# Two attention layers and two feed-forwards on Trainium2: K's weights first in their queue, first query copies by ScalarE, normalisations on VectorE, steps reordered

## The edit

- `wk_raw` is issued first in ScalarE's DMA queue, ahead of `pos` and `dist`; the sync queue waits for it before it issues `wvt`, `wfc` and `wq_raw`.
- On VectorE `xn` of chunk 0 comes before the table look-up `hit`; on TensorE the transposes come before the first look-up product, and the second stands behind the first K projection.
- The two first `q_apart` (n = 0, 1) are made by four ScalarE copies each and no longer by four DMAs each; the rest stay DMAs.
- The normalisations that GpSimd did (chunk 1 behind FF0, chunk 0 behind WA) are done by VectorE.
- The first up-projection of FF1 stands before the last weighting of the values; for that `gated` and `full` of FF1 have a new place in SBUF.
- Places of several steps in `attention_order` are changed.

```diff
--- before.py
+++ after.py
@@ -181,7 +181,7 @@
         rden = [place(f"rden{c}", 20 * K + 2 * NF * 32 + (2 + c) * P, P) for c in range(NC)]
         kxt = place("kxt", 21 * K, NF, P)
 
-        hid_at, ring_at = ((8 * K, 15 * K), (0, 4 * K)), ((12 * K, 13 * K, 14 * K), (12 * K, 13 * K, 14 * K))
+        hid_at, ring_at = ((8 * K, 15 * K), (0, 4 * K)), ((12 * K, 13 * K, 14 * K), (21 * K, 22 * K, 14 * K))
         hid_hi = [[place(f"hid_hi{i}{b}", at, NB, CH, dt=F32R) for b, at in enumerate(hid_at[i])] for i in range(2)]
         hid_lo = [[place(f"hid_lo{i}{b}", at + 2 * K, NB, CH, dt=F32R) for b, at in enumerate(hid_at[i])] for i in range(2)]
         gated, full, gelu = ([place(f"{s}{i}", ring_at[i][k], 2, CH) for i in range(2)]
@@ -242,6 +242,7 @@
         proj_mm, upper_ready, cat_ready = sem("proj_mm"), sem("upper_ready"), sem("cat_ready")
         v_mm, v_ready, gate_mm, gate_ready = (sem(s) for s in ("v_mm", "v_ready", "gate_mm", "gate_ready"))
         k_cleared, q_cleared, v_fixed, gaps_set = (sem(s) for s in ("k_cleared", "q_cleared", "v_fixed", "gaps_set"))
+        q_apart_set = sem("q_apart_set")
         q_apart_in = [sem(f"q_apart_in{k}") for k in range(2)]
         k_apart_in = [sem(f"k_apart_in{k}") for k in range(4)]
         tops_mm, top_taken, negtop_ready, negtop_spread, negtop_mm, negtop_placed, place_in = (sem(s) for s in (
@@ -288,9 +289,6 @@
                                                op1=ALU.mult).then_inc(xn_ready, 1)
 
         TAIL = 5
-        POOL_Z = ((WA, 0),)
-        POOL_XN = ((FF0, 1), (WA, 0))
-
         FAST_TAILS = ((LA, 0), (FF1, 1))
 
         def center(dve, c):
@@ -340,7 +338,7 @@
                 moments(dve, z, c)
                 if (stage, c) in FAST_TAILS:
                     center(dve, c)
-            elif k == 2 and (stage, c) not in POOL_Z:
+            elif k == 2:
 
                 root_taken(dve, len(normed))
                 if (stage, c) in FAST_TAILS:
@@ -354,31 +352,19 @@
                                                        in1=rstd[:, t:t + 1].broadcast_to([P, D]), op0=ALU.subtract,
                                                        op1=ALU.mult).then_inc(dve_own.sem, dve_own.up())
             elif k == 3:
-                if (stage, c) not in POOL_Z and (stage, c) not in FAST_TAILS:
+                if (stage, c) not in FAST_TAILS:
                     dve.wait_ge(dve_own.sem, dve_own.count)
                     nc.vector.tensor_tensor(x[:, cols, :], x[:, cols, :], z[:, cols, :], ALU.add).then_inc(y_ready, TC)
                 if stage != FF1:
                     dve.wait_ge(y_ready, NT * stage + TC * (c + 1))
                     moments(dve, x, c)
-            elif k == 4 and stage != FF1 and (stage, c) not in POOL_XN:
+            elif k == 4 and stage != FF1:
                 apply_x(dve, c)
 
         def pool_tail(pool, stage, c, k):
 
             if k == 0 or k == 1 and stage == LA or k == 3 and stage != FF1:
                 roots(pool, c)
-            if (stage, c) in (POOL_Z if k == 0 else POOL_XN) and k in (0, 3):
-                pool.wait_ge(rstd_ready, len(rooted))
-                src, dst, done = (z, z, pool_own.sem) if k == 0 else (x, xn, xn_ready)
-                for t in tiles_of(c):
-                    step = nc.gpsimd.tensor_scalar(dst[:, t, 0:D], src[:, t, :], mean_var[:, t, 0:1], rstd[:, t:t + 1],
-                                                   ALU.subtract, ALU.mult)
-                    step.then_inc(done, pool_own.up() if k == 0 else 1)
-                if k == 0:
-
-                    pool.wait_ge(pool_own.sem, pool_own.count)
-                    cols = slice(c * TC, (c + 1) * TC)
-                    nc.gpsimd.tensor_tensor(x[:, cols, :], x[:, cols, :], z[:, cols, :], ALU.add).then_inc(y_ready, TC)
 
         def turn_pe(pe, stage, c):
 
@@ -423,11 +409,10 @@
             return order + outs[8:]
 
         def la_pe(pe):
+            pe.wait_ge(ident_in, 16)
+            turn_pe(pe, LA, 0)
             pe.wait_ge(hit_ready, 3)
             pe.matmul(ps[0:H1, 4, 0:TAB], pos[:, :], hit, start=True, stop=True)
-            pe.wait_ge(ident_in, 16)
-            turn_pe(pe, LA, 0)
-            pe.matmul(ps[0:H1, 5, 0:TAB], ones[:, :], hit, start=True, stop=True).then_inc(table_mm, 1)
 
 
             def k_times_x(t):
@@ -455,6 +440,8 @@
                         pe.wait_ge(k_ready, n - 2)
                     three(pe, ps[:, n % 3, :], (xt_hi[:, toks], xt_lo[:, toks]),
                           (wk_hi[:, span(c)], wk_lo[:, span(c)])).then_inc(k_mm, 1)
+                if t == 0:
+                    pe.matmul(ps[0:H1, 5, 0:TAB], ones[:, :], hit, start=True, stop=True).then_inc(table_mm, 1)
                 if t >= 1:
                     k_times_x(t - 1)
             k_times_x(NT - 1)
@@ -580,11 +567,11 @@
             nc.vector.memset(ones[:, :], 1.0).then_inc(hit_ready, 1)
             dve.wait_ge(x_in[0], 16)
             moments(dve, x, 0)
+            apply_x(dve, 0)
             dve.wait_ge(table_src_in, 3 * 16)
             nc.vector.tensor_copy(off_f[:, :], off_i[:, :]).then_inc(hit_ready, 1)
             dve.wait_ge(hit_ready, 2)
             nc.vector.tensor_scalar(hit, dist, off_f[:, 0:1], None, ALU.is_equal).then_inc(hit_ready, 1)
-            apply_x(dve, 0)
             dve.wait_ge(wk_hi_ready, 1)
             nc.vector.tensor_tensor(wk_lo, wk_raw, wk_hi.bitcast(F32), ALU.subtract).then_inc(wk_ready, 1)
             turn_dve(dve, LA, 0)
@@ -832,7 +819,7 @@
 
             def at(time, *step):
                 timed.append((time, len(timed), step))
-            for c, g, time in ((0, 2, -0.5), (0, 3, 0.0), (1, 0, 0.46), (1, 1, 0.66), (1, 2, 1.0), (1, 3, 1.2)):
+            for c, g, time in ((0, 2, -0.5), (0, 3, -0.12), (1, 0, 0.55), (1, 1, 0.7), (1, 2, 1.0), (1, 3, 1.2)):
                 at(time, "cat", c, KEY, g)
                 at(time + 0.08, "cat", c, QUERY, g)
             for c, time in ((0, -0.4), (1, 1.3)):
@@ -842,17 +829,18 @@
             at(0.85, "gate", 1)
             for k in range(TAIL):
                 at((0.03, 0.05, 0.13, 0.19, 0.24)[k], "tail", FF0, 1, k)
-            at(0.38, "turn", WA, 1)
+            at(0.53, "turn", WA, 1)
             for n in range(len(TURNS)):
-                r, begin = n // 2, 0.44 * n - 1.02
-                at(max(begin - 0.3, -1.1 + 0.01 * n, 0.56 if n == 4 else -2), "part", QUERY, n)
+                r, begin = n // 2, 0.44 * n - (0.92 if n == 3 else 1.02)
+                if n >= 2:
+                    at(max(begin - 0.3, -1.1 + 0.01 * n, 0.65 if n == 4 else -2), "part", QUERY, n)
                 at(max(r - 0.96, -0.7) + 0.01 * n, "part", KEY, n)
                 for u in range(QBANKS):
-                    at(begin + 0.4 * u / QBANKS, "top", n, u)
+                    at(begin + (0.32 if n == 3 else 0.4) * u / QBANKS, "top", n, u)
                 at(begin + 0.41, "negate", n)
                 at(begin + 0.42, "spread", n)
-                at(0.1 if n == 1 else begin + 0.52, "place", n)
-                at(0.115 if n == 1 else begin + 0.6, "settle", n)
+                at(0.1 if n == 1 else begin + 0.57, "place", n)
+                at(0.115 if n == 1 else begin + 0.65, "settle", n)
             for n in range(len(ROUNDS)):
                 for k, (u, p) in enumerate((u + b, 2 * h + p) for u in range(0, U, 2) for h in range(2) for b in range(2) for p in range(2)):
                     at(n + k / 16, "prob", n, u, p)
@@ -861,11 +849,11 @@
                 at(n + 1.25, "collect", n)
                 at(n + 1.4, "back", n)
             at(2.07, "late_bias")
-            at(2.5, "flat_turn", 0)
-            at(2.7, "project_out", 0)
+            at(2.74, "flat_turn", 0)
+            at(2.8, "project_out", 0)
             for k in range(TAIL):
-                at((2.72, 2.75, 2.78, 3.2, 3.25)[k], "tail", WA, 0, k)
-            at(3.65, "turn", FF1, 0)
+                at((2.84, 2.88, 2.96, 3.07, 3.18)[k], "tail", WA, 0, k)
+            at(3.5, "turn", FF1, 0)
             timed.sort()
             return [step for _, _, step in timed]
 
@@ -873,21 +861,26 @@
 
             merged = []
             for step in FF_STEPS:
-                merged += [("ff", i) + step, *others.get(step, ())]
+                if ("ff", i) + step not in order:
+                    merged.append(("ff", i) + step)
+                merged += others.get(step, ())
             return merged
 
 
-        order = [("turn", FF0, 0), ("tail", LA, 1, 0)] + feed_forward(0, {
+        order = [("turn", FF0, 0), ("tail", LA, 1, 0)]
+        order += feed_forward(0, {
             (UP, 0, 3): [("tail", LA, 1, 1)], (HIDDEN, 0, 1, 1): [("tail", LA, 1, 2)],
             (HIDDEN, 0, 1, 3): [("tail", LA, 1, 3), ("tail", LA, 1, 4)], (HIDDEN, 0, 2, 2): [("turn", FF0, 1)],
             (UP, 1, 3): [("tail", FF0, 0, 0)], (HIDDEN, 1, 1, 1): [("tail", FF0, 0, 2)],
             (HIDDEN, 1, 1, 3): [("tail", FF0, 0, 3), ("tail", FF0, 0, 4), ("clear", 0)], (HIDDEN, 1, 2, 1): [("turn", WA, 0)],
```

(30 more changed lines are left out.)

## The program it belongs to

```python
x = L0_attn_inputs                        # per core: 1024 tokens x 128, float32
for f in (L0_attn, L0_ffn, L1_attn, L1_ffn):
    x = x + layernorm(f(layernorm(x)))

def L0_attn(x):                           # 16 heads of 64, linear attention
    Q, K, V = sigmoid(x @ W_Q), sigmoid(x @ W_K), x @ W_V
    KV, k_sum = einsum('bnhk,bnhv->bhkv', K, V), K.sum(axis=1)
    out = (einsum('bnhk,bhkv->bnhv', Q, KV) / (einsum('bnhk,bhk->bnh', Q, k_sum) + 1e-8)) @ W_fc
    return layernorm(out + x) * gamma + beta

def ffn(x):                               # 128 -> 512 -> 512 -> 512 -> 128, ternary weights, scales
    h = silu(x @ w1.T * s1) * (x @ w2.T * s2)
    h = gelu(h @ h1.T * t1); h = gelu(h @ h2.T * t2)
    return h @ w3.T * s3

def L1_attn(x):                           # 16 heads of 8
    q, k, v = split(x @ Wqkv.T + bqkv)
    # each query sees the keys 0..64, 96, 128 and 192 places back (68 offsets)
    scores = q . k[n - offset] / sqrt(8) + pos_bias[offset], -inf where n < offset
    out = softmax(scores) . v[n - offset]
    return (out * sigmoid(x @ Wgate.T + bgate)) @ Wout.T + bout
```

## Where the time went without the edit

| | |
|---|---|
| time, median of 3 runs | 345.79 us (344.3 to 346.24) |
| the profiled execution's own time | 346.33 us |
| its span, slowest core | 344.5 us (the eight cores: 332.8 to 344.5) |
| busy: TensorE, VectorE, ScalarE, GpSimd | 293.6, 206.9, 157.5, 81.5 us (85%, 60%, 46%, 24%) |
| chain of waits by engine | TensorE 42%, VectorE 24%, issue 9%, GpSimd 7%, DMA 6%, ScalarE 6%, sync queue 5% |
| TensorE busy and its granted clock, 120 to 150 us | 27.98 of 30 us, 1.00 |
| the same, 150 to 165 us | 11.56 of 15 us, 0.82 |
| the same, 165 to 200 us | 27.98 of 35 us, 0.74 |
| the same, 200 to 250 us | 46.52 of 50 us, 0.99 |

### One profiled run, no edit

One profiled execution on the slowest core, in us unless ns is written; L12 is line 12 of the kernel. 1 busy time (PEld: TensorE's weight loads), 2 busy tenths in 40 slices (PEclk: granted clock), 3 DMA queues, 4 the chain that ended last, 5 costly groups with the idle time before them and its releaser, 6 DMA issues.

```text
span 344.5 us, 5252 instructions; the slowest of 8 cores (332.8 to 344.5 us)
## 1 busy us (share of the span) xinstructions
PE 293.6 (85%) x1892; PEld 233.2 (68%) x1892; DVE 206.9 (60%) x705; ACT 157.5 (46%) x250; POOL 81.5 (24%) x78
## 2 busy tenths in 40 slices
PE   0999979989769999987985799989878888989991
PEld 0499857679747777674874577878656656857781
DVE  2720200387978858848579467687675645585854
ACT  1455134530037677650324248623443557747860
POOL 2288300051140201341021602402233510020101
PEclk9999996999869999997579789999988899999997
DMA  6779810000000000014202213531990000000011
GB/s 156 193 233 270 200 28 0 3 0 2 2 0 0 1 2 0 0 20 86 40 9 37 58 24 58 112 79 30 224 198 0 2 2 0 2 1 0 3 30 30
DMA packets 41042, 18.39 MB, mean 53 GB/s; under 512 B 28868, under 2 KB 37944, under 8 KB 41016
## 3 DMA queue, kind: packets, MB, share of 16 engines
q1 hardware_dynamic: 36520, 10.90, 14.8%
q0 software_dynamic: 4208, 6.51, 7.4%
q10 hardware_dynamic: 288, 0.65, 0.8%
HBM read 12.88 MB, written 0.58 MB: 39 GB/s over the span
## 4 chain that ended last, share of the span: by engine, by line
PE 42%; DVE 24%; issue 9%; POOL 7%; DMA 6%; ACT 6%; SPq 5%; POOLq 0%; ACTq 0%; DVEq 0%
PE ps L1133 4%; DVE ps L1241 4%; DVE stats L261 3%; PE ps L91 3%; PE ps L701 3%; POOL spread L1028 3%; PE ps L702 3%; PE ps L92 3%; PE ps L93 3%; DMA wk_raw<-in_L_WK 3%; PE ps L1082 3%; PE ps L1107 2%; PE ps L1114 2%; POOL rstd L280 2%; SPq L1323 2%
## 5 line engine op out<-in xcount | busy, mean ns | idle before, releaser
L280 POOL TENSOR_TENSOR rstd<-rstd,minus_half 128x4 f32<-128x4 f32 x18 | 19.0, 1054 | 149.8 <-DVE rstd L267 149.8
L701 PE MATMUL ps<-hid_hi,h 128*128 128x512 f32 x128 | 51.4, 402 | 0.5 <-DVE hid_lo L788 0.3
L702 PE MATMUL ps<-hid_lo,h 128*128 128x512 f32 x128 | 50.4, 394 | 0.0
L1241 DVE CUSTOM_DVE_ANT_0 ps<-ps,bias_q 128x224 f32<-128x224 f32 (+6 forms) x128 | 43.9, 396 | 10.2 <-PE ps L1082 9.8
L1191 ACT ACTIVATE prob<-ps 128x512 f32<-128x512 f32 (+2 forms) x46 | 24.7, 541 | 32.9 <-PE ps L1114 32.5
L1082 PE MATMUL ps<-kcat,q_apart 128*128 128x224 f32 (+6 forms) x128 | 27.6, 311 | 7.2 <-DMA q_apart<-qcat 5.3
L1114 PEld LDWEIGHTS ps<-qcat,k_apart 128*128 128x128 f32 x152 | 26.3, 203 | 7.0 <-issue 2.2
L1082 PEld LDWEIGHTS ps<-kcat,q_apart 128*128 128x128 f32 x128 | 22.3, 214 | 11.8 <-DMA q_apart<-qcat 6.7
L763 ACT ACTIVATE hid_hi<-ps,ff_scale 128x512 fp32r<-128x512 f32 x32 | 22.3, 698 | 16.7 <-PE ps L702 16.5
L701 PEld LDWEIGHTS ps<-hid_hi,h 128*128 128x128 f32 x128 | 24.2, 189 | 7.5 <-DVE hid_lo L788 1.1
L1114 PE MATMUL ps<-qcat,k_apart 128*128 128x256 f32 (+3 forms) x152 | 28.1, 291 | 0.9 <-DVE qcat L1261 0.6
(11 more groups left out here) (164 smaller groups left out, 653.4 us busy)
## 6 DMA issues: line engine op xcount, KB each, us to landing
h<-in_L_h1t POOLq DMA_DIRECT2D x2, 1024.0 KB, 13.0
h<-in_L_h2t POOLq DMA_DIRECT2D x2, 1024.0 KB, 13.5
q_apart<-qcat SPq DMA_DIRECT2D x32, 64.0 KB, 2.2
k_apart<-kcat SPq DMA_DIRECT2D x16, 88.0 KB, 3.5
bias_k_lo_raw<-bias_by_distance SPq DMA_DIRECT2D x2, 512.0 KB, 16.4
k_apart<-kcat SPq DMA_DIRECT2D x16, 64.0 KB, 2.0
x<-in_x SPq DMA_DIRECT2D x2, 256.0 KB, 6.6
wk_raw<-in_L_WK ACTq DMA_DIRECT2D x1, 512.0 KB, 8.9
```

The lines of the kernel that those rows point to most:

```text
L280: nc.gpsimd.tensor_tensor(rstd[:, cols], rstd[:, cols], minus_half[:, :], ALU.pow).then_inc(rstd_ready, 1)
L701: pe.matmul(ps[:, bank, :], w[:, k, o * P:(o + 1) * P], hid_hi[i][src][:, k, :], start=(k == 0), stop=False)
L702: return pe.matmul(ps[:, bank, :], w[:, k, o * P:(o + 1) * P], hid_lo[i][src][:, k, :], start=False, stop=(k == NB - 1))
L1241: nc.vector.tensor_tensor_reduce(out=o, in0=o, in1=backwards(bias_q[:, g, 0:cols]), scale=1.0, scalar=-FAR, op0=ALU.add, op1=ALU.max, accu ...
```

## On the chip

Change in run time: +2.0%.

The changed kernel takes 351.48 us (median of 4 runs, 348.7 to 352.66) against 345.05 us for the kernel before: ratio 1.0197, 95% interval 1.0136 to 1.0258, slower. The profiled execution took 352.16 us, its slowest core 350.4 us.

The account below looks back on a forecast made before the run. The prediction saw three stretches bound differently: the opening by transfers, attention by waits for query copies and normalisation, the seam by a table load. +0.5 - 1.8 - 1.3 - 1.5 = -4.1 us gave 341.7 us, range 337.8 to 345.5.

Parts of the forecast that it names:

- The opening costs 0.5 us: Opening: K's weights land about 2 us sooner, but the query stage waits for the reversed bias table, pushed back 0 to 1 us.
- ScalarE's copies win 1.8 us: Start of local attention: four ScalarE copies end near 154.5, removing TensorE's 1.74 us wait for the first query copy; 1.8 us gained.
- VectorE's normalisation wins 1.3 us on the chain: Normalisation ahead of the transposes: VectorE takes 1.14 us against GpSimd's 3.13; 1.3 us counted, about nothing for the second chunk.
- The early first up-projection wins 1.5 us: Seam to last feed-forward: with the first up-projections ahead, the 1.28 us table load runs during the last weighting; 1.5 us gained.
- The way in which it was to end slower: Query stage delayed 3 us or more and VectorE's passes holding up score maxima by the copies' gain: 348 us; slower 0.09.

## Afterwards

### Why the prediction was wrong

The forecast was 341.7 us, 4.1 us faster; the kernel became 2% slower.

**The main cause is the moved places of the first attention rounds, which the forecast priced at nothing.** Put into the kernel before with nothing else, they made it 1.023 (1.0152 to 1.0308) of its time, as slow as the whole change, and the first attention round (from the table load ahead of the first exponential to the 15th exponential, median of the eight cores) grew from 33.1 to 42.3 us. Taken out of the changed kernel, that round fell from 36.9 to 32.7 us and the span of the median core from 344.3 to 338.3 us, against 336.9 to 337.6 in the kernel before: about 6 of its 7 us. The slowest core, which sets the measured time, gained less, from 1.0197 to 1.0128 of before, with intervals that overlap (1.0136 to 1.0258 and 1.0059 to 1.0196). What the trace shows: an engine walks its list in order. With the maxima of n = 3 and the second chunk's transposes moved behind it, the placing product of n = 2 came next on TensorE before its input was made, and TensorE stood 6.26 us for it on every core (6.27 at most): VectorE was still at the second chunk's tail and normalisation, and GpSimd's spread came last. The transposes, the second chunk's projections and their query copies, all behind that wait, came late in their turn, and TensorE stood another 2.1 us for a query copy. In the kernel before, on the core compared, the same passage held waits of 2.96 and 1.49 us. Putting back only the transposes and the maxima of n = 3 split this into waits of 2.45, 1.43 and 2.33 us, won 1 us of the round and made the median core no faster (345.3 us): the set of early places costs the time, not one wait, and which of the others in the set matter was not taken apart. The forecast read the rows of what was removed (waits for a DMA, for GpSimd) and not the new order of steps, where the diff moved the second chunk's transposes from 0.38 to 0.53 of a round and the placings, but for one, later by 0.05 or more.

Step by step:

- *The opening costs 0.5 us, because the query stage waits for a table whose transfers are pushed back.* The mechanism is there: K's weights land after 5.2 us instead of 8.9, but x, which shares the transfers, is first used at 6.7 instead of 3.9 us, the bias row is 2.4 us later, and the first sigmoid of the query stage 0.7 us later (medians). At the end of the first feed-forward nothing of it is left in the median (149.5 against 149.6 us). Up to there the step held, with less than the 0.5 us; for the whole kernel it stays open and may be too small: with the new opening alone the ratio was 1.0111, interval 0.9973 to 1.0249, and the median core 3.5 us slower over three executions, while the old opening in the changed kernel won its median core 1.7 us.
- *ScalarE's copies win 1.8 us.* Wrong. The products for the maxima begin 2.2 us sooner after FF0, but they feed VectorE, which had two projections and two memsets ahead, and the first of these projections waits for a step of ScalarE that now stands behind the copies. VectorE's first maximum starts 3.8 us after FF0, in the kernel before 3.9, and the first spread 9.4 us, before 9.5. Alone the copies gave 0.998 (0.9929 to 1.0032; the forecast's 0.995 lies inside), and the way to the end of the first round was within 0.2 us of before. The wait for the DMA that the forecast removed was TensorE's, and not the last one in that place.
- *VectorE's normalisation wins 1.3 us on the chain.* Right in its direction in the new order, and larger: with it given back to GpSimd the first attention round took 40.5 us and not 36.9. With the old places no run has it by itself; there the round took 32.7 us with all other parts of the change and 33.1 without them.
- *The early first up-projection wins 1.5 us.* Mechanism right, size off, 1.0 us and not 1.5: from the 62nd of the 64 exponentials to the end every run with it took 62.0 us, every run without it 63.0 to 63.1. The first pair of products goes into the wait for the last exponentials and the table load of 1.28 us runs during the weighting, but the transposes of the last round, which wait for the collecting copy, still stand ahead of the second pair of products.
- *The way in which it was to end slower* was the opening together with VectorE's added load. Neither was the main cause: with the old opening the kernel was still at 1.0181 of before, with the normalisations back on GpSimd at 1.0206. The 348 us given for it are nearer to the measured 351.5 than the forecast, but for another reason.

What stays open: with the early places back the kernel is still about 1% slower. 1.3 us of the changed kernel's loss lies in the last round (17.7 against 16.4 us). It is there with the normalisations on either engine, so the late places or the early up-projection bring it; these two were not run apart. The old late places together with the rest of the change are worse, 21.5 us at a mean clock of 0.71. Another 1.7 us lies in the middle rounds (from the 15th to the 47th exponential: 51.3 against 49.6 us). In the changed kernel that is not the clock's doing, as all eight cores took 51.2 to 51.3 us there at a mean clock of 1.00; with the early places back it is 50.3.

Where the clock does fall, the order has a part in it. In the wait of 6.26 us, from 181.68 to 187.94 on one core, TensorE's granted clock fell to the lower of its two levels: it was 1.00 (2.4 GHz) from 175 to 185.5, 0.51 from 185.5 to 192.4 and 1.00 from 192.4 to 200, so the first 4.5 us of work behind the wait ran at 1.2 GHz. The Trainium skill, TensorE: Matmul & The Clock Gate, section "HAM oscillation — how this bites in real kernels", describes it: waits of TensorE for its input send it back to the lower clock, and the work behind them then runs cold. The trace agrees, with the wait and the granted clock just given.

### What to carry to other kernels

When steps of an in-order list are moved, read the new list of each engine: what stands directly ahead of every step that waits for another engine, and what independent work is left to fill the wait. A wait in the trace is worth its length only if the consumer behind it is free; here TensorE's 1.74 us for a DMA hid VectorE's queue. Places tuned for one split of work between engines must be judged with that split: with the rest of the change, the old late places gave a last round of 21.5 us and the new ones 16.9 to 18.4, while in the kernel before the old ones gave 16.4. And one stretch, or the slowest core alone, can mislead: the slowest core lay 4 to 6 us above the median one, so look at the median core as well.

### What the runs showed of the hardware

- Four tiles of 128x128 normalised: GpSimd 3.12 to 3.13 us, VectorE 1.14 us; GpSimd's root of a 128x4 tile takes 1.01 us, nearly as much as VectorE's whole pass over the four tiles.
- A spaced copy within SBUF landed 2.07 us after its last issue (64 KB, median 2.2 us), and each of its four issues took the sync queue 0.6 us; four ScalarE copies of 32 partitions and 512 columns took 2.55 us together. The Trainium skill, DMA: Bandwidth & Descriptors, section "Anatomy of one DMA — SWDGE (gpsimd) path", gives a fixed cost of about 2.0 us for a DMA issued by GpSimd; the 2.07 us here, issued by the sync engine, is near it.
- Identical code differs by its clock, from core to core within one execution: the 32 exponentials from the 15th to the 47th took 49.6 us on five cores of the kernel before, at a mean clock of 1.00, and 51.2 us on the other three, at 0.97. With the new opening alone, which leaves this code as it was, two cores took 52.7 us at 0.94.
